# A transformer block on one core: batches in groups of three, three and two, and FFN weights loaded a second time with inputs on partitions

**Trace summary.** The page is one execution under the profiler, slowest core; times in us unless marked ns, Lnnn a source line. Parts: engine busy times, 40 slices in busy tenths (PEclk is TensorE's granted clock), DMA queues, the critical chain, the costliest instruction groups (busy, mean ns, idle before and its releaser), DMA issues. The chain is left out here.

```text
span 81.4 us, 1726 instructions
## 1 busy us (share of the span) xinstructions
PE 70.0 (86%) x638; PEld 54.3 (67%) x638; DVE 55.0 (68%) x140; ACT 40.4 (50%) x70; POOL 29.8 (37%) x67
## 2 busy tenths in 40 slices
PE   3989999999898999984999999959994998949920
PEld 1337788887588999964889886738873464236700
DVE  0360039479756999587889469944699879969370
ACT  4599201658448036452224598172053639989200
POOL 6000424442750198997002780202325320217400
PEclk9999999999999999999999999999999999999999
DMA  0999999997000299286900000000000000000034
GB/s 18 219 325 373 409 376 378 383 432 316 8 8 0 54 229 263 59 180 165 233 26 0 0 8 0 0 0 8 0 0 0 0 12 0 0 0 0 0 133 165
DMA packets 5592, 9.72 MB, mean 119 GB/s; under 512 B 592, under 2 KB 4304, under 8 KB 5328
## 3 DMA queue, kind: packets, MB, share of 16 engines
q1 hardware_dynamic: 5440, 9.55, 36.5%
q10 hardware_dynamic: 144, 0.06, 0.3%
HBM read 6.58 MB, written 0.61 MB: 88 GB/s over the span
## 5 line engine op out<-in xcount | busy, mean ns | idle before, releaser
L954 PE MATMUL ps<-wtok,xraw 128*128 128x256 f32 (+1 forms) x60 | 16.8, 437 | 0.6 <-DMA xraw<-patches 0.5
L954 PEld LDWEIGHTS ps<-wtok,xraw 128*128 128x128 f32 (+1 forms) x60 | 12.5, 215 | 4.4 <-DMA wtok<-w_tok 2.1
L365 POOL TENSOR_TENSOR rstd<-veps,minus_half 128x1 f32<-128x1 f32 (+2 forms) x9 | 5.6, 622 | 11.3 <-DVE veps L648 6.9
L640 DVE SCALAR_TENSOR_TENSOR h<-small,ps 128x256 f32<-128x256 f32 (+1 forms) x5 | 2.4, 480 | 7.8 <-PE ps L954 7.8
L500 ACT ACTIVATE xn<-h,shift,rstd 128x256 f32<-128x256 f32 (+1 forms) x5 | 3.0, 600 | 7.9 <-POOL shift L377 7.9
L729 DVE TENSOR_TENSOR rot<-act_qk,trig 128x592 f32<-128x592 f32 x8 | 5.8, 763 | 1.6 <-ACT act_qk L519 1.6
L612 ACT ACTIVATE rotT<-ps,deq 128x592 f32<-128x592 f32 x8 | 6.0, 854 | 1.6 <-DVE hmx L887 1.6
L939 PE MATMUL ps<-filler 128*128 128x512 bf16 x18 | 5.6, 449 | 1.3 <-POOL filler L348 1.3
L744 DVE TENSOR_TENSOR em<-ps,mask 74x592 f32<-74x592 f32 x8 | 5.9, 764 | 0.8 <-PE ps L1003 0.8
L365 POOL TENSOR_TENSOR rrms<-rms,minus_half 128x1 f32<-128x1 f32 (+1 forms) x4 | 2.4, 588 | 11.2 <-DVE rms L759 11.2
L397 POOL TENSOR_SCALAR w1s<-w1s,winv 128x256 f32<-128x256 f32 x8 | 5.9, 749 | 0.4 <-DVE winv L705 0.4
(11 more groups left out here) (122 smaller groups left out, 149.5 us busy)
## 6 DMA issues: line engine op xcount, KB each, us to landing
rotT<-rot SPq DMA_DIRECT2D x8, 296.0 KB, 4.1
xraw<-patches SPq DMA_DIRECT2D x3, 384.0 KB, 6.1
wq<-w_qkvu SPq DMA_DIRECT2D x2, 512.0 KB, 7.5
w1s<-w SPq DMA_DIRECT2D x1, 1024.0 KB, 10.5
w2s<-w SPq DMA_DIRECT2D x1, 1024.0 KB, 12.6
out<-y SPq DMA_DIRECT2D x4, 148.0 KB, 1.9
wtok<-w_tok SPq DMA_DIRECT2D x1, 384.0 KB, 4.5
wtok<-w_tok SPq DMA_DIRECT2D x1, 256.0 KB, 3.8
```

Of the source, the lines that this page charges most:

```text
L365: return nc.gpsimd.tensor_tensor(dst, src, minus_half[0:n, 0:dst.shape[1]], ALU.pow)
L954: last = nc.tensor.matmul(ps[0:n, acc_bank("tok", i), 0:D], x_tile(i)[:, k, :], wtok[:, k, :], start=k == 0, stop=k == KF - 1)
```

**Starting point.**

| | before |
|---|---|
| time, median of 3 | 83.53 us (82.65 to 83.89) |
| profiled execution, its own time | 83.41 us |
| its span | 81.4 us |
| PE busy | 70.0 us (86%) |
| DVE busy | 55.0 us (68%) |
| ACT busy | 40.4 us (50%) |
| POOL busy | 29.8 us (37%) |
| granted TensorE clock | 1.0 of full speed |
| read from HBM | 6.58 MB |

**Task.**

```python
h = patches(x) @ tok_W                       # (16, 36, 768) x (768, 256)
h = concatenate([cls_tok, h], axis=1)        # (16, 37, 256)
xn = layernorm(h)
q, k, v, u = split(xn @ qkvu_w.T + qkvu_b)   # 8 heads of 32 for q, k, v
q, k = lrpe(silu(q)), lrpe(silu(k))          # [q cos, q sin]: 64 per head
energy = (q @ k.T) * exp(slope_rate * tril)
out = srmsnorm(energy @ v)                   # over the 256 channels
h = h + (u * out) @ out_w.T + out_b
# FFN: activations quantised with one scale for the tensor, weights per output channel
s_w = max(abs(w), axis=1) / 127
wq = round(w / s_w) * s_w
h = h + ffn(layernorm(h))                    # 256 -> 1024, relu, 1024 -> 256
```

**Change tried.** Each half is cut into groups of three, three and two batches (111, 111 and 74 tokens), so six score, mix, gate and square steps and six value projections take the place of eight, eight, four, four and eight. The FFN weights are loaded as before for the maxima, and a second time transposed by the host, with inputs on partitions. The inverse scales are written to a row in DRAM and read back to all partitions. GpSimd multiplies the transposed weights with that row, ScalarE rounds in one pass (add a large number) and writes float16 in a second (subtract it). The transposes of weights and their reading back are gone; the sums of w2 over its inputs, which had come with a ScalarE pass, are 16 small matmuls more. The mask is built in three steps, and the order of each engine's list is changed.

```diff
-PAIRS = HB // 2
-QP = 2
-QUARTERS = 2 * PAIRS // QP
+GROUP_B = (3, 3, 2)
+HG = len(GROUP_B)
+GROUPS = 2 * HG
...
+            sp.dma_start(w2t[:, :, :], w2_t).then_inc(w2t_in, 16)
+            sp.wait_ge(wq_hi_done, KD)
+            sp.wait_ge(wq_lo_dve, 3)
+            sp.wait_ge(wq_lo_pool, 1)
+            sp.dma_start(w1t[:, :, :], w1_t).then_inc(w1t_in, 16)
...
+            def inverse_out(a):
+                n = (FT, KD)[a]
+                sp.wait_ge(winv_done, a + 1)
+                sp.dma_start(inv_row[inv_cut[a]].rearrange("(p t) -> p t", t=n),
+                             winv[:, a * FT:a * FT + n]).then_inc(inv_out[a], 16)
+
+            def inverse_in(a):
+                sp.wait_ge(inv_out[a], 16)
+                sp.dma_start(inv_b[:, inv_cut[a]], inv_row[inv_cut[a]].partition_broadcast(P)).then_inc(inv_in[a], 16)
+
+            rotated(0, 0)
+            rotated(0, 1)
+            inverse_out(0)
+            rotated(1, 0)
+            inverse_in(0)
+            rotated(1, 1)
+            inverse_out(1)
+            inverse_in(1)
...
-            def scale_weights(a):
...
-                    nc.gpsimd.tensor_scalar(src, src, winv[:, j:j + 1], MAGIC, ALU.mult, ALU.add).then_inc(wround_done, 1)
+            def scale_w1(k):
+                pool.wait_ge(w1t_in, 16)
+                pool.wait_ge(inv_in[0], 16)
+                for lo in range(0, FT, FT // 2):
+                    part = w1t[:, k, :].rearrange("p (t c) -> p t c", t=FT)[:, lo:lo + FT // 2, :]
+                    nc.gpsimd.tensor_tensor(part, part, inv_1[:, lo:lo + FT // 2, :], ALU.mult).then_inc(wscaled, 1)
+
+            def scale_w2(c):
+                pool.wait_ge(w2t_in, 16)
+                pool.wait_ge(inv_in[1], 16)
+                part = w2t[:, 2 * c:2 * c + 2, :].rearrange("p t (m c) -> p t m c", m=KD)
+                nc.gpsimd.tensor_tensor(part, part, inv_2.unsqueeze(1).to_broadcast([P, 2, KD, P]),
+                                        ALU.mult).then_inc(wscaled, 1)
...
-            scale_weights(0)
+            scale_w1(0)
+            scale_w1(1)
             rms_scale(0)
-            scale_weights(1)
+            scale_w2(0)
+            scale_w2(1)
             rms_scale(1)
             ln2_scale(0, 1)
+            scale_w2(2)
             ln2_scale(1, 2)
+            scale_w2(3)
             rms_scale(2)
             rms_scale(3)
             ln2_scale(2, 3)
+            rms_scale(4)
             ln2_scale(3, TT)
...
+            def weights_round(j):
+                src, _ = weight_part(j)
+                act.wait_ge(wscaled, 2 * (j + 1))
+                nc.scalar.activation(src, src, ACT.Identity, bias=magic[:, :]).then_inc(wround_done, 1)
+
+            def weights_quant(j):
+                src, dst = weight_part(j)
+                act.wait_ge(wround_done, j + 1)
+                nc.scalar.activation(dst, src, ACT.Identity, bias=minus_magic[:, :]).then_inc(wquant_done, 1)
...
             rotate(1, 0)
+            weight_max(1, 0, 1)
             values(1, 0)
             values(1, 1)
             rotate(1, 1)
             mask_scores(0)
             mask_scores(1)
-            mask_scores(2)
             values(1, 2)
             gated(0)
...
             mask_scores(4)
-            mask_scores(5)
             residual(1)
             ln2_apply(0)
             ln2_stats(1)
+            gated(3)
+            mask_scores(5)
+            ln2_apply(1)
             ln2_max(1)
...
-            def transpose_weights(j):
...
-            transpose_weights(3)
             transpose_h()
-            pe.wait_ge(acc_read_dve, read_value("ssq", 3))
-            keep_warm(6, 4)
+            pe.wait_ge(acc_read_dve, read_value("ssq", 4))
+            keep_warm(6, 2)
             sum_weights()
```

More of the change, by code:

```diff
@@ L47 @@
 HN = HB * N
-PAIRS = HB // 2
-QP = 2
-QUARTERS = 2 * PAIRS // QP
-QN = 2 * QP * N
-TILE_QUARTER = [(min(P * (i + 1), T) - 1) // QN for i in range(TT)]
+GROUP_B = (3, 3, 2)
+HG = len(GROUP_B)
+GROUPS = 2 * HG
+G_FIRST = [N * (HB * (g // HG) + sum(GROUP_B[:g % HG])) for g in range(GROUPS)]
+G_TOK = [N * GROUP_B[g % HG] for g in range(GROUPS)]
+TILE_GROUP = [max(g for g in range(GROUPS) if G_FIRST[g] < min(P * (i + 1), T)) for i in range(TT)]
 NA = H // 2
@@ L69 @@
 N_ROW = 3 * D
-PN = 2 * N
-S_RAMP, S_TRIL, S_THETA, S_SLOPE = 0, N, N + PN, N + PN + KD
-N_FIRST = N + PN + KD + H
+GB = max(GROUP_B)
+GN = GB * N
+S_RAMP, S_TRIL, S_THETA, S_SLOPE = 0, N, 2 * N, 2 * N + KD
+N_FIRST = 2 * N + KD + H
 S_ID, S_CLS, S_SAME = N_FIRST, N_FIRST + P, N_FIRST + P + TT
-N_CONST = N_FIRST + P + TT + PN
+N_CONST = N_FIRST + P + TT + GB
 N_EARLY = N_CONST + N_COLS + R_VB
-CONSTS = 13
+CONSTS = 14
 W_CHUNKS = 3
 W_CUTS = (0, 1, 3, KF)
-ACC_BANKS, ACC_BANKS_LATE = (4, 0, 1, 5, 6, 7), (1, 0)
+ACC_BANKS, ACC_BANKS_LATE = (0, 1, 4, 5, 6, 7), (0, 1)
 B_TR, B_OUT, B_SCORE = 2, 2, 4
@@ L176, in vit_block @@
         rstd2 = sb("rstd2", [P, TT])
[L178 to L181, removed]
+        h2, xn2 = h, xn
+        w1t = wq
+        inv_1 = inv_b[:, 0:F].rearrange("p (c t) -> p t c", t=FT)
+        inv_2 = inv_b[:, F:F + D].rearrange("p (c m) -> p m c", m=KD)
         xh = xraw[:, 0:2 * KD * T].rearrange("p (s t) -> p s t", t=T)
@@ L279, in last_in_bank @@
             return max(n for n in range(before) if banks[n] == bank)
-        def ssq_tiles(g):
-            return range(g, g + 1) if g < 3 else range(3, TT)
         def w_chunk(c):
@@ L299, in x_tile, with group, mixed @@
             return xraw[:, x_cols(i)].rearrange("p (k t) -> p k t", k=KF)
[L301 to L307, removed]
+        def group(g):
+            return slice(G_FIRST[g], G_FIRST[g] + G_TOK[g])
+        def mixed(g):
+            return ps[:, B_OUT + g % 2, 0:KD * G_TOK[g]].rearrange("q (k t) -> q k t", k=KD)
         hidden_scaler = "VSVVSVSV"
@@ L329, in _, with rotated @@
             sp.dma_start(w2s[:, :, :], w2).then_inc(w2_in, 16)
[L332 to L337, removed]
+            sp.dma_start(w2t[:, :, :], w2_t).then_inc(w2t_in, 16)
[3 more added lines that the diff above has]
+            sp.dma_start(w1t[:, :, :], w1_t).then_inc(w1t_in, 16)
+            def rotated(hf, x):
+                sp.wait_ge(rot_done, 4 * hf + 2 * x + 2)
+                for c in range(2):
+                    sp.dma_start(rotT[:, x, c::2, hf * HN:(hf + 1) * HN],
+                                 rot[64 * c:64 * c + 64, x, :, :, hf * HN:(hf + 1) * HN]).then_inc(rotT_in[x][hf], 16)
+            inv_cut = (slice(0, F), slice(F, F + D))
+            def inverse_out(a):
[14 more added lines that the diff above has]
+            inverse_in(1)
             for m in range(KD):
@@ L368, in _ @@
             pool.wait_ge(mask_exp, H)
-            heads = mask[0:PN, :, :, :].rearrange("p c a n -> p (c a) n")
-            nc.gpsimd.tensor_tensor(heads, heads, cst[0:PN, S_SAME:S_SAME + PN].unsqueeze(1).to_broadcast([PN, H, PN]),
-                                    ALU.mult).then_inc(mask_done, 1)
+            heads = decay[0:GN, :, :, :].rearrange("p c a n -> p (c a) n")
+            for e in range(GB):
+                cut = slice(e * N, (e + 1) * N)
+                nc.gpsimd.tensor_scalar(mask[0:GN, :, :, cut].rearrange("p c a n -> p (c a) n"), heads,
+                                        cst[0:GN, S_SAME + e:S_SAME + e + 1], None, ALU.mult).then_inc(mask_done, 1)
             for i in range(TT):
@@ L390, in _, with rms_scale @@
                                         ALU.add).then_inc(hb_done, 1)
-            def scale_weights(a):
-                pool.wait_ge(winv_done, a + 1)
-                for j in range((0, FT)[a], (FT, FT + KD)[a]):
-                    src = w1s[:, j, :] if a == 0 else w2s[:, j - FT, :]
-                    nc.gpsimd.tensor_scalar(src, src, winv[:, j:j + 1], MAGIC, ALU.mult, ALU.add).then_inc(wround_done, 1)
[L399 to L403, removed]
+            def scale_w1(k):
[10 more added lines that the diff above has]
+                                        ALU.mult).then_inc(wscaled, 1)
+            def rms_scale(i):
+                pool.wait_ge(acc_read_dve, read_value("ssq", i))
+                inv_sqrt(rrms[:, i:i + 1], rms[:, i:i + 1], P).then_inc(rrms_done, 1)
             def ln2_scale(lo, hi):
@@ L526, in gate @@
                                      bias=vec[:, col:col + 1]).then_inc(acc_read_act, 1)
[L528 to L545, removed]
@@ new lines, in weight_part @@
+            def weight_part(j):
+                if j < KD:
+                    return w1t[:, j, :], w1T[:, j, :]
+                cut = slice(FT // 2 * (j - KD), FT // 2 * (j - KD + 1))
+                return w2t[:, cut, :], w2T[:, cut, :]
+            def weights_round(j):
[6 more added lines that the diff above has]
+                nc.scalar.activation(dst, src, ACT.Identity, bias=minus_magic[:, :]).then_inc(wquant_done, 1)
@@ L587, in _ @@
             gate(1, 0)
+            squares(2)
             gate(1, 1)
-            weights_T(0)
+            weights_round(0)
```

(148 more changed lines are left out.)

100 lines of the change are left out of this document (44 added, 56 removed).

**Predicted.** It took TensorE's ordered list to bound the kernel from 28 to 55 us, then a chain over the last tiles, then the FFN. 5.0 us freed less 3.2 returned left about 1.8: 81.8 us, range 79.8 to 84.2.

**After the run.** The kernel now needs 7.4% more time.

| | before | changed |
|---|---|---|
| time, median | 83.50 us (82.65 to 83.89, 4 executions) | 89.70 us (88.67 to 90.80, 4 executions) |
| ratio | | 1.074 (95% interval 1.058 to 1.090) |
| span of the profiled execution | 81.4 us | 88.9 us |
| PE / DVE / ACT / POOL busy | 70.0 / 55.0 / 40.4 / 29.8 us | 69.6 / 57.3 / 40.9 / 34.5 us |
| mean granted TensorE clock | 1.0 | 0.942 |

A forecast was written before the change was run, and what follows sets the result against it.

The forecast's parts named there:

- the first term: TensorE's list, 28 to 55 us: 1.8 + 2.4 + 0.8 = 5.0 us of its time freed.
- the second: Second half: VectorE's wait for the inverse root of tile 1 and extra GpSimd steps return 3.2 us.
- fewer projections, no transposes and no wait for their reading back: TensorE: two value projections (0.9 us each), four weight transposes (0.61 us each) and a 0.84 us wait go, 5.0 us.
- the groups' part of the sum: TensorE: two value projections of 0.9 us go, one in each half, 1.8 us; score and mix keep their total.
- the other 3.2 us of that sum: TensorE: four weight transposes (2.4 us) and the wait for their reading back (0.8 us) go.
- ScalarE's work would stay about the same: ScalarE: four readings back are traded for four roundings, about nothing in time.
- the wait and GpSimd's extra steps return 3.2 us: Second half: w2's write, read back and two 1.26 us scalings precede tile 1's root; VectorE waits, 3.2 us returned.
- the strongest way to slower: w2's read-back and scalings take twice as long, tile 1's root at 54 not 51 us: loss about 1.3, 84.8 us.

**Why the prediction was wrong.**

The prediction was 81.8 us, faster; the changed kernel took 89.7 us against 83.5. Its sum was 5.0 us of TensorE's time freed, 3.2 given back by a wait, 1.8 left (83.5 - 1.8 is 81.7). Against the runs, the first term was worth 1.6 us and the second cost 7.8.

**The main cause.** GpSimd's ordered list puts the scalings of the transposed weights, and the wait for the inverse scales read back from DRAM, ahead of the inverse roots, one small operation for each token tile, that the residuals of the first two tiles need. The second of them, for tile 1, is on the chain of work that ended last. Three kernels show it, each beside the kernel before: with GpSimd's eight scalings left out and nothing waiting for the trips, and with all else of the change in place, 81.93 us (ratio 0.984, 0.973 to 0.996); with the waits put back and no scalings, 85.42 us (1.028, 1.015 to 1.042); with both, 89.70 us (1.074, 1.058 to 1.090). So the waits are worth about 3.5 us and the scalings about 4.3 us by the medians, 3.7 and 3.8 by the ratios. The split holds in this order, waits first. Scalings without the wait weren't measured cleanly: multiplied by a constant they began early, held up VectorE's operations, and the kernel took 90.27 us. And it is the wait that puts the scalings of w1 beside the roots: in the kernel before, GpSimd's scalings of w1 took 5.85 us as well, but ended at 38.04, well ahead of the root of tile 0 at 43.44; in the changed kernel they began at 42.60.

The profiles add up in the same way. From the start of the first mask to the first FFN matmul (one profiled execution each):

| kernel | first mask | residual, tile 1 | last gate | first FFN matmul | mask to FFN |
|---|---|---|---|---|---|
| before | 36.79 | 49.99 | 55.71 | 64.88 | 28.1 us |
| groups of three, weights as before | 36.22 | 47.90 | 52.57 | 63.89 | 27.7 us |
| changed, no wait and no scalings | 35.01 | 46.44 | 50.68 | 62.51 | 27.5 us |
| changed, waits alone | 35.15 | 48.95 | 54.05 | 66.33 | 31.2 us |
| changed, scalings with one number | 35.25 | 52.20 | 57.72 | 69.99 | 34.7 us |
| changed | 37.01 | 54.58 | 61.34 | 72.49 | 35.5 us |

The waits add 3.7 us and the scalings by one number 3.5. The last 0.8, between single executions, is what scalings by two tensors hold up on VectorE, less what they save by being shorter: the two ahead of the root of tile 1 take 2.51 us in place of 2.95.

Most of it arises ahead of the residual of tile 1, which comes 11.4 us after the first mask without waits and scalings, 13.8 with the waits and 17.6 in the changed kernel. Of the last 3.8 us, about 2.3 are the two scalings of w2 between the arrival of the row and the root, and 1.0 is VectorE's scaling of w2's maxima, held up by the scalings of w1.

**Step: fewer projections, no transposes and no wait for their reading back free 5.0 us of TensorE.** The work went, but only the groups brought time. With groups of three, three and two and the weights' path of before, the kernel took 81.02 us (0.974, 0.960 to 0.988), a gain of 2.5 us where the groups' part of the sum was 1.8. Taking the transposes away as well, with no scaling in their place, gave 81.93 us, so the other 3.2 us of that sum (four transposes and a wait) brought nothing that can be measured. Why isn't shown: that kernel also has the second loads, twice the passes of ScalarE over w1 and w2, and 16 small matmuls more, and in its profiled execution it ran nearly 7 us at half clock, where two of its out projections took 2.05 and 1.97 us; with the groups alone these took 1.11 and 1.07. A gain may be hidden behind that. All in all 83.5 - 81.9 = 1.6 of the 5.0 us reached the end with the chain of the next step taken away, 3.4 fewer than the sum had. That ScalarE's work would stay about the same held: it was busy 40.4 us before and 40.9 after.

**Step: the wait and GpSimd's extra steps return 3.2 us. This is the step that failed;** the chain was the right one and its size was wrong. The chain is: the inverse scales of w2 go to DRAM and come back, GpSimd does two scalings, and only then the inverse root of tile 1. Priced against the change without waits and scalings, it cost 89.7 - 81.9 = 7.8 us, 4.6 more than the 3.2 of the prediction.
- A write and a read back were taken as 1.9 us "or somewhat more" each, from stores of results. They took 2.9 and 4.0 us for w2, and the row was there for GpSimd at 51.47 us in place of about 48. The two scalings took 2.51 us, just what the prediction had, so the root of tile 1 came at 53.94 us, not 51.
- The scalings of w1 were left out. Four of them, 1.5 us each, stand ahead of the root of tile 0, which came at 48.50 where it had come at 43.44. This root isn't on the chain that ended last, since w2's row came later still; there w1's scalings cost only the 1.0 us of VectorE's at its head. But they are the next to bind: with the trip of w2 alone taken away, the chain went through them and the kernel still took 88.51 us. The prediction counted two scalings; eight took 6.0 + 5.1 = 11.1 us.
- What follows the root was assumed to take its old time. From the residual of tile 1 to the first FFN matmul it took 14.9 us before and 17.9 after; 1.1 of these 3.0 us came with the groups, with which alone it took 16.0. Two more scalings lie there, and TensorE, idle from 52.0 to 56.6 us, was granted 0.50 of its clock until about 66: an out projection of 1.13 us took 2.08. How much of the loss the clock carries stays open: 14 filler matmuls in that gap left the time at 89.1 us, since the clock fell at other gaps. The kernel with the waits and no scalings had 10 us at half clock, as many as the changed kernel, and took 85.42 us, so the clock doesn't set the changed kernel apart by itself.

**Step: the strongest way to slower, the root of tile 1 at 54 us, would cost 84.8.** The root came at 53.94, just there, and the time was 4.9 us longer than that. That the root was met is luck: the case had the read-back and the scalings take twice their time, but the scalings took their old time and the write and the read-back were long. The case also kept the whole 5.0 us of gain, of which 3.4 weren't there, and the stretch behind the root at its old length.

**Rival theories.** That the groups are the worse tiling fell with the 81.02 us. That the wait for the row is nearly all of the loss fell with the kernel that keeps the waits and drops the scalings, 85.42. That the second loads or ScalarE's second passes are the loss fell with the kernel that keeps both and drops waits and scalings, 81.93. That VectorE, held up by GpSimd, is most of the loss fell with scalings by one number, which hardly hold it up; with them the kernel still took 89.32 us.

**What to carry to other kernels.**

Before work is given to an engine that has time to spare, look at what small step on the critical path stands behind it in that engine's ordered list: here 11 us of scalings on an engine that was busy 37% of the span delayed two inverse roots of 0.55 us. Where two late inputs stand in one list, follow the chain that ended last, and ask which chain is next: taking away the trip of w2 alone left 88.51 us of 89.70. A value that changes its layout by way of DRAM costs two landings, 6.9 us here for 1 KB out and 128 KB back, so the consumer belongs behind everything that doesn't need it. Price such a chain to the point where the stages rejoin, with every operation that stands ahead, and not only with those of the part that changed last.

**What the runs showed of the hardware.**

A GpSimd operation on two tensors in SBUF kept VectorE's operations waiting until it ended. A VectorE scaling of 8 numbers for each partition took 6.51 us beside four such operations in a row (it began 0.4 us ahead of them, beside another GpSimd operation on two tensors), where it takes 0.17; two rotations, products of two tensors, took 2.85 and 3.84 us in place of 1.45. GpSimd waited too: its four scalings took 7.56 us beside the rotations and 5.95 without, and in the kernel before, two of eight scalings by one number for each partition took 1.51 and 1.64 us beside the rotations, the median of the eight 0.47. Beside GpSimd scalings by one number the VectorE scaling took 0.17 us, and a normalisation took 0.70 and 0.46 us in place of 0.40, where it had taken 1.36 and 1.12 beside two-tensor ones.

The Trainium skill ("SBUF — State Buffer", section "SBUF: two separate sides") says that VectorE and GpSimd share a pair of ports, locked by one of them for a whole instruction, for VectorE operations in a two-port mode or, against a GpSimd operation that reads SBUF, with two inputs in SBUF. The 6.51 us and the rotations agree with that. The 6.51 us show besides that four GpSimd operations in a row can pass without this VectorE operation getting in between; the rotations did get in between. The 0.17 us beside one-number scalings doesn't agree with a lock by every GpSimd operation; the measurement decides.

For the two writes to DRAM, size made no visible difference: 4 KB took 2.7 us from issue to landing and 1 KB 2.9. The row read back to 128 partitions took 4.0 us for 128 KB alone and 7.1 for 512 KB among the loads of the rotated tiles, so what the size alone costs isn't shown.
